# Two transformer layers on one core: last values ahead of the first scores of layer 1, a store in halves, new slots

**Profile.** The page is one execution under the profiler, slowest core; times in us unless marked ns, Lnnn a source line. Parts: engine busy times, 40 slices in busy tenths (PEclk is TensorE's granted clock), DMA queues, the critical chain, the costliest instruction groups (busy, mean ns, idle before and its releaser), DMA issues.

```text
span 942.1 us, 14630 instructions
## 1 busy us (share of the span) xinstructions
PE 812.1 (86%) x4860; PEld 490.4 (52%) x4860; DVE 580.4 (62%) x1662; ACT 495.7 (53%) x881; POOL 437.3 (46%) x445
## 2 busy tenths in 40 slices
PE   6789878999878987979898889998999898689877
PEld 2455546567433644645645445676646363434545
DVE  6679766756647753778648846767746754636121
ACT  1388866667502345868732466677732426155521
POOL 4789796955101445795502737497201122113220
PEclk8799989999968999979999999999999998888989
DMA  8897985445640117646841046365521126100000
GB/s 238 198 304 219 312 231 156 124 135 159 177 79 2 46 33 167 196 131 167 259 89 46 24 113 175 118 211 190 138 42 46 46 68 157 24 1 2 2 23 23
DMA packets 80046, 114.75 MB, mean 122 GB/s; under 512 B 7691, under 2 KB 43359, under 8 KB 79971
## 3 DMA queue, kind: packets, MB, share of 16 engines
q1 hardware_dynamic: 79971, 113.81, 43.3%
HBM read 86.33 MB, written 2.10 MB: 94 GB/s over the span
## 4 chain that ended last, share of the span: by engine, by line
PE 63%; DVE 16%; ACT 8%; issue 7%; DMA 3%; SPq 1%; POOL 1%; DVEq 0%; ACTq 0%
PE psD L943 12%; PE psD L931 11%; PE psE L965 7%; PE psC L978 6%; PE psD L903 5%; PE psS L957 4%; PE psC L1023 4%; PE psD L919 3%; DVE tiles L1379 3%; PE psD L910 2%; PE psS L993 2%; ACT tiles L694 2%; PE psE L1011 2%; ACT prob L703 2%; PE psD L889 2%
## 5 line engine op out<-in xcount | busy, mean ns | idle before, releaser
L567 POOL TENSOR_TENSOR tiles<-tiles,mask_neg 128x512 f32<-128x512 f32 x256 | 298.6, 1197 | 60.3 <-DMA tiles<-in_fside_Bx16xSxS 54.1
L1379 DVE CUSTOM_DVE_ANT_0 tiles<-psS,tiles 128x512 f32<-128x512 f32 x256 | 173.3, 686 | 119.4 <-PE psS L957 109.2
L703 ACT ACTIVATE prob<-psE 128x512 f32<-128x512 f32 x256 | 151.3, 599 | 78.3 <-PE psE L965 71.1
L694 ACT ACTIVATE tiles<-tiles,rmax 128x512 f32<-128x512 f32 x224 | 162.2, 726 | 42.7 <-DVE rmax L1379 41.9
L965 PE MATMUL psE<-ident,tiles 128*128 128x128 f32 x1024 | 162.5, 282 | 13.2 <-ACT prob L703 12.9
L965 PEld LDWEIGHTS psE<-ident,tiles 128*128 128x128 f32 x1024 | 126.8, 144 | 63.7 <-ACT prob L703 34.5
L613 POOL TENSOR_SCALAR_AFFINE_SELECT prob<-prob 128x256 f32<-128x256 f32 x128 | 51.6, 428 | 192.8 <-ACT prob L715 192.8
L931 PE MATMUL psD<-hT,w 128*128 128x512 f32 x256 | 130.7, 631 | 10.4 <-DVE work L1345 6.8
L1394 DVE CUSTOM_DVE_ANT_0 junk<-psS,later 128x128 bf16<-128x128 f32 x192 | 82.5, 444 | 82.5 <-PE psS L993 81.9
L943 PE MATMUL psD<-w,work 128*128 128x256 f32 x512 | 131.8, 384 | 1.7 <-ACT hT L746 1.7
L957 PE MATMUL psS<-qk 96*128 96x512 bf16 x256 | 101.3, 397 | 24.5 <-DVE rmax L1379 18.3
(11 more groups left out here) (122 smaller groups left out, 1036.1 us busy)
## 6 DMA issues: line engine op xcount, KB each, us to landing
tiles<-in_fside_Bx16xSxS SPq DMA_DIRECT2D x256, 256.0 KB, 3.1
qk<-work SPq DMA_DIRECT2D x96, 256.0 KB, 5.4
w<-in_L_cond_W SPq DMA_DIRECT2D x12, 1024.0 KB, 5.4
res<-in_x SPq DMA_DIRECT2D x4, 512.0 KB, 6.4
out<-x SPq DMA_DIRECT2D x3, 512.0 KB, 2.9
mask_u<-in_mask_Bx1xSxS_bk SPq DMA_DIRECT2D x4, 256.0 KB, 5.2
qk<-mT SPq DMA_DIRECT2D x64, 3.0 KB
prob<-in_L_cond_W_ada SPq DMA_DIRECT2D x1, 512.0 KB
```

The source lines that it names most:

```text
L567: pool.tensor_tensor(tile(b, s), tile(b, s), mask_neg[:, tile_of(s)[1], :], ALU.add).then_inc(masked, 1)
L694: act.activation(tile(b, s), tile(b, s), ACT.Identity, scale=-1.0, bias=rmax[0][:, s:s + 1]).then_inc(shifted_a, 1)
L703: act.activation(prob0[:, part_no % 2, j, :, s % 2 * P:(s % 2 + 1) * P], psE[:, e_no(0, b, s) % 2, :].rearrange("p (k q) -> p k q", k=T), ...
L1379: dve.tensor_tensor_reduce(tile(b, s), psS[:, n % 2, :], tile(b, s), 1.0, -3e38, ALU.add, ALU.max, rmax[0][:, s:s + 1]).then_inc(s_drained, 1)
```

**Timings so far.**

| | us |
|---|---|
| median of 3 executions | 942.32 (942.27 to 947.09) |
| profiled execution, its own time | 943.82 |
| its span | 942.1 |
| PE busy | 812.1 (86%) |
| DVE busy | 580.4 (62%) |
| ACT busy | 495.7 (53%) |
| POOL busy | 437.3 (46%) |
| share of PE in the chain that ended last | 63% |

**Computes.**

```python
def _L0_cond_ref(src, src_mask, timestep, attention_bias, ...):
    emb = silu(_sin_emb(timestep)) @ W_ada + b_ada
    scale, shift = jnp.split(emb[:, None, :], 2, axis=-1)
    x = _ln(src) * (1.0 + scale) + shift
    q, k, v = heads(x @ Wq + bq), heads(x @ Wk + bk), heads(x @ Wv + bv)
    scores = q @ k.T / math.sqrt(HEAD_DIM) + attention_bias
    probs = softmax(jnp.where(src_mask, -jnp.inf, scores))
    x = x + (merge(probs @ v) @ Wo + bo)
    h = _ln(x) * g2 + beta2
    return x + _gelu2(h @ W1 + b1) @ W2 + b2

def _L1_cond_ref(x, gate_score, ...):
    h = layernorm(x, gamma1, beta1)
    Q, K, V = heads(h @ Wq + bq), heads(h @ Wk + bk), heads(h @ Wv + bv)
    attn = softmax(jnp.where(causal, Q @ K.T / np.sqrt(D_HEAD), -jnp.inf))
    x1 = x + merge(attn @ V) @ Wo + bo
    x2 = x1 + gelu(layernorm(x1, gamma2, beta2) @ W1 + b1) @ W2 + b2
    return x + gate_score[:, None, None] * (x2 - x)
```

**Patch.** Three things. In the first Y phase TensorE calls the dense streams up to slot 2 before the first scores; by the plan of Y 0 these are the last values of the attention ahead (slot 1) and the turn of its context (slot 2). The rows of the last sequence are stored in two halves, each once its own half is ready. And nearly all slots in PLANS are changed, by one to ten.

```diff
@@ PLANS @@
-    ("X", -1): Plan(pre=(0, 1), ln=6, ada=5, t1=14, qk=16, qk_by=4),
-    ("X", 0): Plan(tail=(0, 0), turn=5, out=(9, 10), late=(0, 1, (3, 4)), ln2=13, t2=18, ffn=(0, 0), f1=(21, 22, 24, 25, 27, 28, 31, 31), step=0, f2=(34, 43), per=3.0, pre=(1, 0), ln=50, t1=57, qk=58, qk_by=2, v=(65, 67)),
-    ("Y", 0): Plan(tail=(0, 1), turn=2, out=(9, 10), ln2=13, t2=19, ffn=(0, 1), f1=(20, 22, 24, 26, 28, 30, 32, 34), step=0, f2=(37, 46), per=2, x1=56, masks=44, pre=(0, 2), ln=22, ada=17, t1=57, qk=58, qk_by=3, v=(72, 76)),
-    ("X", 1): Plan(tail=(1, 0), turn=2, out=(9, 13), ln2=17, t2=27, pre=(1, 1), ln=22, t1=30, qk=32, qk_by=4, v=(50, 54)),
-    ("Y", 1): Plan(tail=(0, 2), turn=4, out=(9, 12), ln2=15, t2=32, ffn=(1, 0), f1=(1, 3, 5, 5, 10, 13, 14, 17), step=1, f2=(20, 33), per=1.5, x1=66, masks=44, pre=(0, 3), ln=21, ada=16, t1=44, qk=49, qk_by=5, v=(67, 71)),
-    ("X", 2): Plan(tail=(1, 1), turn=4, out=(9, 12), ln2=16, t2=28, ffn=(0, 2), f1=(2, 3, 5, 7, 10, 13, 15, 17), step=0, f2=(19, 31), per=3.0, pre=(1, 2), ln=38, t1=44, qk=47, qk_by=2, v=(55, 57)),
-    ("Y", 2): Plan(tail=(0, 3), turn=5, out=(9, 12), ln2=15, t2=28, ffn=(1, 1), f1=(1, 3, 5, 7, 10, 13, 15, 17), step=1, f2=(20, 31), per=2.25, early=(0, 3), g1=(38, 40, 41, 43, 44, 46, 49, 49), g_step=0, g2=(53, 59), g_per=2.0, x1=65, pre=(1, 3), ln=67, t1=67, qk=72, qk_by=2),
-    ("Y", 3): Plan(tail=(1, 2), turn=9, out=(7, 8), late=(1, 3, (3, 6)), ln2=12, t2=20, ffn=(1, 2), f1=(21, 23, 24, 25, 25, 27, 29, 33), step=1, f2=(57, 83), per=0.8, x1=66),
-    ("end", 3): Plan(tail=(1, 3), turn=0, out=(11, 11), ln2=13, t2=19, ffn=(1, 3), f1=(31, 33, 34, 37, 38, 38, 38, 41), step=1, f2=(42, 48), per=2.0),
+    ("X", -1): Plan(pre=(0, 1), ln=4, ada=4, t1=12, qk=15, qk_by=4),
+    ("X", 0): Plan(tail=(0, 0), turn=5, out=(9, 10), late=(0, 1, (3, 4)), ln2=13, t2=19, ffn=(0, 0), f1=(21, 22, 24, 25, 27, 28, 31, 31), step=0, f2=(35, 43), per=3.5, pre=(1, 0), ln=50, t1=57, qk=58, qk_by=2, v=(66, 72)),
+    ("Y", 0): Plan(tail=(0, 1), turn=2, out=(8, 10), ln2=15, t2=20, ffn=(0, 1), f1=(20, 22, 24, 26, 28, 30, 32, 35), step=0, f2=(36, 45), per=2.5, x1=52, masks=42, pre=(0, 2), ln=19, ada=12, t1=56, qk=58, qk_by=2, v=(74, 76)),
+    ("X", 1): Plan(tail=(1, 0), turn=2, out=(11, 13), ln2=18, t2=25, pre=(1, 1), ln=22, t1=37, qk=41, qk_by=4, v=(60, 64)),
+    ("Y", 1): Plan(tail=(0, 2), turn=5, out=(9, 12), ln2=15, t2=31, ffn=(1, 0), f1=(2, 3, 5, 5, 10, 13, 14, 19), step=1, f2=(20, 33), per=1.5, x1=66, masks=40, pre=(0, 3), ln=21, ada=18, t1=44, qk=49, qk_by=5, v=(67, 73)),
+    ("X", 2): Plan(tail=(1, 1), turn=4, out=(9, 12), ln2=18, t2=28, ffn=(0, 2), f1=(0, 3, 5, 8, 10, 13, 15, 17), step=0, f2=(20, 31), per=3.0, pre=(1, 2), ln=38, t1=47, qk=49, qk_by=2, v=(58, 60)),
+    ("Y", 2): Plan(tail=(0, 3), turn=5, out=(9, 12), ln2=15, t2=29, ffn=(1, 1), f1=(1, 2, 5, 7, 10, 14, 15, 18), step=1, f2=(21, 32), per=3.5, early=(0, 3), g1=(38, 40, 41, 43, 44, 46, 49, 49), g_step=0, g2=(53, 60), g_per=2.25, x1=66, pre=(1, 3), ln=67, t1=67, qk=72, qk_by=2),
+    ("Y", 3): Plan(tail=(1, 2), turn=8, out=(6, 9), late=(1, 3, (4, 6)), ln2=15, t2=20, ffn=(1, 2), f1=(26, 27, 28, 28, 28, 29, 33, 37), step=1, f2=(58, 82), per=0.8, x1=59),
+    ("end", 3): Plan(tail=(1, 3), turn=1, out=(7, 7), ln2=16, t2=21, ffn=(1, 3), f1=(28, 32, 36, 37, 38, 39, 41, 44), step=0, f2=(50, 51), per=2.5),
@@ SyncE, at the end @@
-            store(B - 1)
-            sp.wait_ge(y_out, 16 * B)
+            for i in range(2):
+                sp.wait_ge(y_ready, 2 * (B - 1) + i + 1)
+                sp.dma_start(out_dram[B - 1][:, 2 * i:2 * i + 2, :], out_rows(B - 1)[:, 2 * i:2 * i + 2, :]).then_inc(y_out, 16)
+            sp.wait_ge(y_out, 16 * (B + 1))
@@ TensorE, phase_y @@
                 for slot in range(Y_SLOTS):
                     u, i = divmod(slot, 4)
+                    if b == 0 and slot == 0:
+
+                        all_upto(dense, 2)
                     if u < H:
                         scores1(b, u, i)
```

**Outcome.** The kernel now needs 0.92% less time.

The changed kernel takes 938.14 us, median of 7 runs (936.68 to 939.72). The kernel before, run again beside it, has a median of 946.52 us over 7 runs (942.27 to 949.51). The ratio is 0.9908, 95% interval 0.9885 to 0.9931: 0.9% faster, about 8.7 us by the ratio (the medians are 8.4 us apart). The trace shown of before is of an execution quicker than the median (943.82 us, span 942.1); the trace after has a span of 935.3 us. So a difference of the two traces is somewhat smaller than the ratio says.

What follows compares the result with a forecast made beforehand. The prediction took TensorE at the start of Y 0 to be bound by a transfer, not arithmetic. It summed 942.3 - 4.2 (values and turn) - 0.7 (store) - 0.7 (slots) = 936.7 us, range 931.5 to 942.

Steps and rivals of the forecast that it cites:

- The last values and the turn of the context fit into the wait for the copied queries and keys: Start of Y 0: both run inside TensorE's 4.63 us idle time, scores still start when the transfer lands; 4.2 us counted.
- What leaves the path is 3.64 + 1.08 us: Start of Y 0: values and context turn leave the path behind the transfer, about 4.7 us, counted as 4.2 for VectorE's division.
- The new slots elsewhere only shuffle work; 0.7 us: Slots elsewhere in the kernel: changes only shuffle work that fills gaps of TensorE, given 0.7 us.
- The strongest way to a slower end: too few slots between the second norm and its transposes: Y 0 and Y 3: TensorE meets unfinished rows, two more waits up to 4.6 us, giving 947.5 us; slower 0.08.
- The halved store; 0.7 us: End of kernel: storing the first half earlier shortens the 3.3 us exposed after the last store's issue by an estimated 0.7 us.
- The sum, 5.6 us, and the time, 936.7 us: Whole kernel: 942.3 less 4.2 for values and turn, 0.7 for the store and 0.7 for slots gives 936.7 us.

**Why the prediction was right in direction and too small in size.**

The main cause of the measured 0.9% is that phase Y 0, the first attention of layer 1, became 9.1 us shorter (107.1 to 98.0 us in the traces), about half of it by the early call and half by the new slots of that same phase. With the call alone, Y 0 took 102.2 us; with its row of slots alone 102.2; with both and the halved store 97.0. In Y 0 the two gains of 4.9 us add up. By the whole kernel's time the call alone had the ratio 0.9967 (0.9942 to 0.9991), the row alone 0.9936 (0.9914 to 0.9959), and both with the halved store, all other slots as before, 0.9895 (0.9869 to 0.9921), against 0.9908 for the whole change.

1. *The last values and the turn of the context fit into the wait for the copied queries and keys; 4.2 us.* Right in place, and about right in size: 4.9 us in Y 0 with the call alone, about 3 us (0.9 to 5.5) in the whole kernel. The scores still began with the transfer, at 261.5 us instead of 260.8; the row of before gave their wait no releaser, the one after names the copy. From X 1 to the end it took 575.2 us with the call alone, 573.9 before; the next two phases did not take the gain back.

2. *What leaves the path is 3.64 + 1.08 us.* The sum was usable, the reason given for it incomplete. These durations were long because TensorE had stood idle for 4.63 us and then had a granted clock of 0.50, its level of 1.2 GHz. When the idle time was filled with useless matmuls and the order left alone, the values took 1.93 us and the turn 0.63. The stretch up to the 17th of the score maxima, the first quarter of Y 0, became 3.3 us shorter and Y 0 as a whole 2.3 us; the call made them 5.9 and 4.9 us shorter. So about half of that gain can be had from the clock alone, without any change of order; this rests on one execution of each. The prediction used the rate of 2.1 us at the full clock but did not say that the same work had a second price. The Trainium skill, page "TensorE: Matmul & The Clock Gate", section "What's actually happening", states that a clock gate halves TensorE's clock after it has been idle; the runs agree, with 0.50 behind the wait and 0.95 behind the useless matmuls.

3. *The new slots elsewhere only shuffle work; 0.7 us.* This step failed. The new row of Y 0 alone has the ratio 0.9936 (0.9914 to 0.9959), about 6 us, and Y 0 became 4.9 us shorter by it. The prediction looked at TensorE's gaps in general and not at what VectorE does in the slots of Y 0. There, the residual and the statistics of the second norm stood between maxima that the next scores wait for: that wait fell from 6.8 to 2.2 us with the row that moves the norm from slot 13 to 15, while the wait for the normalised rows grew by 2.0. The other eight rows gave nothing visible in sum: the whole table without call and store has 0.9949, no better than the one row. Which of the numbers in the row does how much was not tried, so the part of the norm's slot is read from the waits and not isolated. Part of the 4.9 us may be the clock, which was granted at 0.75 instead of 0.67 in the first quarter of Y 0.

4. *The strongest way to a slower end: too few slots between the second norm and its transposes.* The mechanism is real and its size was overstated. Two more such waits came, one in each of the phases named, Y 0 and Y 3, but of up to 2.8 us each and not 4.6. The wait for normalised rows rose from 1.1 to 3.1 us in Y 0 and from 10.1 to 14.0 us in all, where up to 9.2 us more were feared. In Y 0 it came with a larger gain. The feared 947.5 us are 936.7 + 9.2 and another 1.6 us for a falling clock, for which the prediction shows no working.

5. *The halved store; 0.7 us.* From the last vector instruction to the end it is 2.5 us instead of 3.4, in the changed kernel and in the one with eight rows put back: 0.8 us. It is read from the traces and was not timed alone, being smaller than the scatter of the times. The Trainium skill, page "DMA: Bandwidth & Descriptors", section "Anatomy of one DMA — SWDGE (gpsimd) path", gives 2.0 us of fixed cost plus bytes over 436 GB/s for a transfer issued by GpSimd; this one is issued by SyncE. An estimate by that page is 2.6 us for 256 KB and 3.2 us for 512 KB. The traces come near to it with 2.5 and 3.4 us, which count the end of the program too.

6. *The sum, 5.6 us, and the time, 936.7 us.* The sum was 3 us short: a ratio of 0.9941 where 0.9908 (0.9885 to 0.9931) was measured. The terms, read from the traces, are 4.9 us for the call, 4.9 for the row of Y 0 instead of 0.7 for all slots, and 0.8 for the store; they come to more than the measured 8.7 us, and in the two traces the rest of the kernel is 2.3 us longer outside Y 0. That the predicted time lies only 1.4 us from the measured 938.14 is luck, because two deviations cancel: the kernel before has a median of 946.52 us over more runs, not 942.3, and the gain was larger. The three times at hand, 942.27, 942.32 and 947.09, already had that spread, and the lower two were taken for the rule.

**What to carry to other kernels.**

Where an engine waits for a transfer at the border of two phases, look for work of the phase ahead that it does right behind the wait: moved in front, it cost nothing here that the traces show, and its measured duration may be the one at the low clock, so that the gain is larger than the duration at full clock. Look first when the inputs of that work are ready. At the start of Y 3 the 32 matmuls of layer 1's values also run at the low clock, behind a wait of 2.15 us for the copy (4.50 us, where 8 us earlier they took 2.36). But GpSimd masks the last probabilities until 796.90 us and the values begin at 797.24, so by this trace there is little to move in front. When a table of slots is changed, ask of each row what the *other* engine has to finish before the next scores; a norm's statistics two slots later were part of a row worth as much as the reordering, though its share in the row was not isolated. Take the parts of a change one by one: here one row out of nine and three lines of code held nearly all that was measured of it.

**What the runs showed of the hardware.**

Useless matmuls can shorten a stretch: with 20 matmuls of 128x512 bf16, 4.48 us long, put into the wait for the copy, the granted clock of the five microseconds from 261 us was 0.95 instead of 0.50, and the 32 matmuls of the values took 1.93 us instead of 3.64.

The granted clock also differs between executions of one and the same order of work. From the start of Y 2 to that of Y 3 the kernel before and the kernel with the useless matmuls do the same; their granted clock was 0.99 and 0.95 and the time 114.8 and 117.4 us:

```profile
682.59:797.35 114.76, 102.04 (x528) 59.23 (x531) 65.47 (x214) 45.30 (x85) 19.52 (x36) 0.99 0.26 68
```

```profile
677.80:795.20 117.40, 106.11 (x524) 61.40 (x523) 65.30 (x215) 45.31 (x85) 19.07 (x35) 0.95 0.25 64
```

The busy time of VectorE is the same (65.5 and 65.3 us), that of TensorE 4.1 us longer at the lower clock. Such differences are as large as a part of this change, so the phase where the edit sits tells more than the whole span. Why the clock differs between executions stays open.
